# Quantising the first product's inputs: the first pass on ScalarE, the other two on VectorE, none on GpSimd; context loaded in halves, its two bf16 parts made in the next stage

**Profiler page.** The page is one execution under the profiler, slowest core; times in us unless marked ns, Lnnn a source line. Parts: engine busy times, 40 slices in busy tenths (PEclk is TensorE's granted clock), DMA queues, the critical chain, the costliest instruction groups (busy, mean ns, idle before and its releaser), DMA issues. The chain is left out here.

```text
span 1738.7 us, 27579 instructions
## 1 busy us (share of the span) xinstructions
PE 1557.3 (90%) x9560; PEld 930.5 (54%) x9560; DVE 1199.9 (69%) x2221; ACT 1075.7 (62%) x1922; POOL 1014.5 (58%) x702
## 2 busy tenths in 40 slices
PE   2798999999999999689789999999977889999778
PEld 0375666666666653335555555555423767675333
DVE  7446678787877787773566767676654577779664
ACT  1338878777788774331487877777771376657251
POOL 6627758667677664443466776577642266646261
PEclk9899999999999999899999999999998999999888
DMA  3214456465554455500145543554351156556510
GB/s 121 115 62 102 110 128 147 92 152 139 105 143 98 104 126 113 209 0 21 83 109 134 137 122 89 135 136 95 82 125 66 47 127 148 109 109 130 154 80 25
DMA packets 245610, 188.30 MB, mean 108 GB/s; under 512 B 23728, under 2 KB 237104, under 8 KB 238304
## 3 DMA queue, kind: packets, MB, share of 16 engines
q1 hardware_dynamic: 236624, 146.17, 36.0%
q10 hardware_dynamic: 8848, 40.37, 7.2%
HBM read 76.35 MB, written 1.05 MB: 45 GB/s over the span
## 5 line engine op out<-in xcount | busy, mean ns | idle before, releaser
L1035 POOL TENSOR_TENSOR l1x_probs<-l1x_exp,l1x_probs 128x768 bf16<-128x768 f32 x128 | 233.5, 1828 | 101.5 <-ACT l1x_probs L747 101.3
L1035 POOL TENSOR_TENSOR l2x_probs<-l2x_exp,l2x_probs 128x512 bf16<-128x512 f32 x128 | 163.7, 1282 | 128.4 <-ACT l2x_probs L747 128.4
L739 ACT ACTIVATE l1x_exp<-psum,l1x_exp_bias,l1x_q_scale 128x768 f32<-128x768 f32 x128 | 126.6, 989 | 118.7 <-DVE l1x_exp_bias L926 117.5
L31 PE MATMUL psum<-round_weights_hi,context_T_hi 128*128 128x256 bf16 (+1 forms) x640 | 172.2, 269 | 10.8 <-PEq L1577 6.1
L33 PE MATMUL psum<-round_weights_hi,context_T_lo 128*128 128x256 bf16 (+1 forms) x640 | 172.2, 269 | 0.0
L32 PE MATMUL psum<-round_weights_lo,context_T_hi 128*128 128x256 bf16 (+1 forms) x640 | 172.1, 269 | 0.0
L1040 POOL TENSOR_TENSOR round_weights_lo<-round_weights,round_weights_hi 128x1024 bf16<-128x1024 f32 (+1 forms) x60 | 124.3, 2076 | 70.7 <-ACT round_weights_hi L780 70.7
L1035 POOL TENSOR_TENSOR l3x_probs<-l3x_exp,l3x_probs 128x768 bf16<-128x768 f32 x64 | 116.5, 1824 | 75.5 <-ACT l3x_probs L747 75.5
L739 ACT ACTIVATE l2x_exp<-l2x_exp,l2x_exp_bias 128x512 f32<-128x512 f32 x128 | 91.8, 717 | 96.0 <-DVE l2x_exp_bias L918 94.7
L747 ACT ACTIVATE l1x_probs<-l1x_exp 128x768 bf16<-128x768 f32 x128 | 136.7, 1068 | 1.0
L924 DVE TENSOR_REDUCE l1x_score_max<-psum 128x1 f32<-128x768 f32 x128 | 121.8, 952 | 15.1 <-PE psum L33 14.9
(11 more groups left out here) (375 smaller groups left out, 4787.2 us busy)
## 6 DMA issues: line engine op xcount, KB each, us to landing
l1x_pT<-l1x_prob_blocks SPq DMA_DIRECT2D x504, 96.0 KB, 2.3
l2x_pT<-l2x_prob_blocks SPq DMA_DIRECT2D x504, 64.0 KB, 2.0
l3x_pT<-l3x_prob_blocks SPq DMA_DIRECT2D x248, 96.0 KB, 2.3
round_weights<-l_qkv_dram ACTq DMA_DIRECT2D x12, 1536.0 KB, 6.9
l1x_wo_raw<-l_wo_dram ACTq DMA_DIRECT2D x7, 1024.0 KB, 4.7
l2x_wo_raw<-l_wo_dram ACTq DMA_DIRECT2D x7, 1024.0 KB, 5.5
round_weights<-l_qkv_dram SPq DMA_DIRECT2D x4, 1536.0 KB, 10.2
l3f_w_raw<-l_w_dram SPq DMA_DIRECT2D x6, 1024.0 KB, 13.8
```

The costliest lines, as they stand in the source:

```text
L31: pe.matmul(out, lh, rh, start=first, stop=False)
L739: act.activation(E[:], E[:] if self.rope else c.ps[:, lo:hi], ACT.Exp, bias=self.bias[:, i:i + 1], scale=scale, accum_out=self.sums[:, i:i ...
L1035: pool.tensor_tensor(low, self.E[u % 3][:], high, ALU.subtract).then_inc(self.p_lo, 1)
```

**Starting point.**

| | us |
|---|---|
| median of 3 runs | 1742.48 (1740.25 to 1743.17) |
| the profiled execution | 1740.48, span 1738.7 |
| busy: TensorE | 1557.3 (90%) |
| busy: VectorE | 1199.9 (69%) |
| busy: ScalarE | 1075.7 (62%) |
| busy: GpSimd | 1014.5 (58%) |
| first stage ends, in the profiled execution | 48.96 |
| second stage's last write of x ends | 97.64 |

**Task.**

```python
def fake_quant(x, scale, zp):
    q = jnp.clip(jnp.round(x / s + z), 0.0, 255.0)
    return (q - z) * s

q1 = fake_quant(x1, x1_scale, x1_zp)   # x1: the normalised state
q2 = fake_quant(x2, x2_scale, x2_zp)   # x2: the context
return jnp.matmul(q1, q2)
...
# the feed-forward of layer 0 that follows it
base = jnp.einsum('bsi,oi->bso', x, W_org)
q = jnp.einsum('bi,ki->bk', x.mean(axis=1), Wq)
coeffs = jax.nn.softmax(scores, axis=-1)
h = jnp.einsum('bsi,eir->bser', x, lora_down)
delta = jnp.einsum('be,bser,ero->bso', coeffs, h, lora_up)
```

**Modification.** ScalarE does the first pass of every quantised tile: a multiplication by the inverse scale, an addition of the zero point, and a floor at zero (Relu). VectorE does the other two on all twelve tiles: minimum with 255 together with the addition of the rounding constant, and the subtraction of it with the shift by 128. The small scalar terms are made ahead of the normalisation. The context is loaded in two halves, and the first batch's product follows its own column sum on TensorE. The high and low parts of the transposed context are made in the second stage, on ScalarE behind its weights and on GpSimd behind its weights, so the loaded transposed context stays in its buffer until the second stage ends.

```diff
@@ -170,27 +170,25 @@
         self.wait_lo(eng, DC)
 
 
-def setup_and_quant_product(nc, core, a):
+def setup_and_quant_product(nc, core, a, ctxT_raw):
 
     c = core
     KT = SC // P
-    BY_VECTOR = 5
     ln = LayerNorm(c, turn=False)
-    loaded_x, loaded_small, loaded_ctx, loaded_ctxT = (c.sem(n) for n in (
-        "loaded_x", "loaded_small", "loaded_ctx", "loaded_ctxT"))
-    ident_steps, gates_done, ctxT_hi, ctxT_lo = (c.sem(n) for n in (
-        "ident_steps", "gates_done", "ctxT_hi_done", "ctxT_lo_done"))
+    loaded_x, loaded_small, loaded_ctxT = (c.sem(n) for n in ("loaded_x", "loaded_small", "loaded_ctxT"))
+    loaded_ctx = [c.sem(f"loaded_ctx{half}") for half in range(NB)]
+    ident_steps, gates_done, q1_floored, q2_floored = (c.sem(n) for n in (
+        "ident_steps", "gates_done", "q1_floored", "q2_floored"))
     q1_done, q1_turned, q1T_done = (c.sem(n) for n in ("q1_done", "q1_turned", "q1T_done"))
     q2_done, colsum_done, colsum_saved, prod_done = (c.sem(n) for n in (
         "q2_done", "colsum_done", "colsum_saved", "prod_done"))
-    inv_done, q2_done_pool, q2_chain = (c.sem(n) for n in ("inv_done", "q2_done_pool", "q2_chain"))
+    inv_done = c.sem("inv_done")
     with ExitStack() as st:
         ctx_nat = c.sb("context_rows", [P, NB * KT, D], ctx=st)
-        ctxT_raw = c.sb("context_T_raw", [P, DC, NB * SC], ctx=st)
         q1 = c.sb("q1", [P, NT, D], BF16, st)
         q2 = c.sb("q2", [P, NB * KT, D], BF16, st)
         q1T = c.sb("q1_T", [P, DC, TOK], BF16, st)
-        q1f = c.sb("q1_float", [P, D], F32, st)
+        q1f = c.sb("q1_float", [P, NT, D], F32, st)
         q2f = c.sb("q2_float", [P, NB * KT, D], F32, st)
         qs = c.sb("quant_scalars_in", [P, 4], F32, st)
         inv = c.sb("quant_inverse_scales", [P, 2], F32, st)
@@ -203,13 +201,6 @@
         tmp = c.sb("l0x_sum", [P, NT, D], F32, st)
         gin = c.sb("gates_in", [P, 8], F32, st)
 
-        def quantise_context(eng, link, k, done):
-
-            v = q2f[:, k, :]
-            link(eng.tensor_scalar(v, ctx_nat[:, k, :], inv[:, 1:2], qs[:, 3:4], ALU.mult, ALU.add))
-            link(eng.tensor_scalar(v, v, 0.0, 255.0, ALU.max, ALU.min))
-            eng.tensor_scalar(q2[:, k, :], v, ROUND, -ROUND - 128.0, ALU.add, ALU.add).then_inc(done, 1)
-
         with nc.Block() as block:
 
             @block.sync
@@ -217,7 +208,9 @@
                 sp.dma_start(c.x[:], a["x"]).then_inc(loaded_x, 16)
                 sp.dma_start(gin[:], a["gates"]).then_inc(loaded_small, 16)
                 sp.dma_start(qs[:], a["quant"]).then_inc(loaded_small, 16)
-                sp.dma_start(ctx_nat[:], a["context"]).then_inc(loaded_ctx, 16)
+                for half in range(NB):
+                    tiles = slice(half * KT, (half + 1) * KT)
+                    sp.dma_start(ctx_nat[:, tiles, :], a["context"][:, tiles, :]).then_inc(loaded_ctx[half], 16)
                 sp.dma_start(ctxT_raw[:], a["context_T"]).then_inc(loaded_ctxT, 16)
 
             @block.gpsimd
@@ -232,31 +225,21 @@
                 pool.wait_ge(ident_steps, 5)
                 pool.tensor_copy(c.ident16[:], c.ident[:]).then_inc(ident_steps, 1)
                 ln.gpsimd(pool)
-                pool.wait_ge(loaded_ctx, 16)
-                pool.wait_ge(loaded_small, 32)
-                pool.wait_ge(inv_done, 1)
-                steps = count(1)
-
-                def pool_link(ins):
-                    n = next(steps)
-                    ins.then_inc(q2_chain, 1)
-                    pool.wait_ge(q2_chain, n)
-
-                for k in range(BY_VECTOR, NB * KT):
-                    quantise_context(pool, pool_link, k, q2_done_pool)
-                for d in range(DC):
-                    pool.wait_ge(ctxT_hi, d + 1)
-                    pool.tensor_tensor(c.ctxT[1][:, d, :], ctxT_raw[:, d, :], c.ctxT[0][:, d, :],
-                                       ALU.subtract).then_inc(ctxT_lo, 1)
 
             @block.scalar
             def _(act):
                 act.wait_ge(loaded_small, 32)
                 act.activation(c.gates[:], gin[:], ACT.Tanh).then_inc(gates_done, 1)
-                for d in range(DC):
-                    if d == 0:
-                        act.wait_ge(loaded_ctxT, 16)
-                    act.activation(c.ctxT[0][:, d, :], ctxT_raw[:, d, :], ACT.Copy).then_inc(ctxT_hi, 1)
+                act.wait_ge(inv_done, 1)
+                for t in range(NT):
+                    ln.wait_normed(act, t + 1)
+                    act.activation(q1f[:, t, :], c.xn[:, t, :], ACT.Relu, bias=qs[:, 1:2], scale=inv[:, 0:1])\
+                       .then_inc(q1_floored, 1)
+                for k in range(NB * KT):
+                    if k % KT == 0:
+                        act.wait_ge(loaded_ctx[k // KT], 16)
+                    act.activation(q2f[:, k, :], ctx_nat[:, k, :], ACT.Relu, bias=qs[:, 3:4], scale=inv[:, 1:2])\
+                       .then_inc(q2_floored, 1)
                 for d in range(DC):
                     act.wait_ge(q1_turned, d + 1)
                     act.activation(q1T[:, d, :], c.bank(d), ACT.Copy).then_inc(q1T_done, 1)
@@ -264,29 +247,25 @@
             @block.vector
             def _(dve):
                 link = Chain(dve, c)
+                dve.wait_ge(loaded_small, 32)
+                dve.reciprocal(inv[:], qs[:, 0:4:2]).then_inc(inv_done, 1)
+                link(dve.tensor_scalar(cz[:], qs[:, 1:4:2], -1.0, 128.0, ALU.mult, ALU.add))
+                link(dve.tensor_scalar(kcc[:], cz[:, 0:1], cz[:, 1:2], float(SC), ALU.mult, ALU.mult))
                 dve.wait_ge(loaded_x, 16)
                 ln.vector_norm(dve)
-                dve.wait_ge(loaded_small, 32)
-                dve.reciprocal(inv[:], qs[:, 0:4:2]).then_inc(inv_done, 1)
-                dve.wait_ge(inv_done, 1)
-                link(dve.tensor_scalar(cz[:], qs[:, 1:4:2], -1.0, 128.0, ALU.mult, ALU.add))
-                link(dve.tensor_scalar(kcc[:], cz[:, 0:1], cz[:, 1:2], float(SC), ALU.mult, ALU.mult))
                 dve.wait_ge(gates_done, 1)
                 link(dve.tensor_scalar(gss[:], qs[:, 0:1], qs[:, 2:3], c.gates[:, 0:1], ALU.mult, ALU.mult))
-
-
                 for t in range(NT):
-                    ln.wait_normed(dve, t + 1)
-                    link(dve.tensor_scalar(q1f[:], c.xn[:, t, :], inv[:, 0:1], qs[:, 1:2], ALU.mult, ALU.add))
-                    link(dve.tensor_scalar(q1f[:], q1f[:], 0.0, 255.0, ALU.max, ALU.min))
-                    link(dve.tensor_scalar(q1f[:], q1f[:], ROUND, -ROUND, ALU.add, ALU.add))
-                    dve.tensor_scalar(q1[:, t, :], q1f[:], -128.0, 0.0, ALU.add, ALU.add,
+                    dve.wait_ge(q1_floored, t + 1)
+                    link(dve.tensor_scalar(q1f[:, t, :], q1f[:, t, :], 255.0, ROUND, ALU.min, ALU.add))
+                    dve.tensor_scalar(q1[:, t, :], q1f[:, t, :], -ROUND - 128.0, 0.0, ALU.add, ALU.add,
                                       accum_out=rs[:, t:t + 1]).then_inc(q1_done, 1)
-                    dve.wait_ge(q1_done, t + 1)
-                    link(dve.tensor_scalar(rs2[:, t:t + 1], rs[:, t:t + 1], cz[:, 1:2], None, ALU.mult))
-                dve.wait_ge(loaded_ctx, 16)
-                for k in range(BY_VECTOR):
-                    quantise_context(dve, link, k, q2_done)
+                for k in range(NB * KT):
+                    dve.wait_ge(q2_floored, k + 1)
+                    link(dve.tensor_scalar(q2f[:, k, :], q2f[:, k, :], 255.0, ROUND, ALU.min, ALU.add))
+                    dve.tensor_scalar(q2[:, k, :], q2f[:, k, :], -ROUND - 128.0, None, ALU.add).then_inc(q2_done, 1)
+                dve.wait_ge(q1_done, NT)
+                link(dve.tensor_scalar(rs2[:], rs[:], cz[:, 1:2], None, ALU.mult))
                 for b in range(NB):
                     dve.wait_ge(colsum_done, b + 1)
                     dve.tensor_scalar(csb[:, b, :], c.bank(4 + b), cz[:, 0:1], kcc[:, 0:1],
@@ -311,18 +290,17 @@
                     last.then_inc(q1_turned, 1)
                 for b in range(NB):
                     for k in range(KT):
-                        n = b * KT + k
-                        by_vector = n < BY_VECTOR
-                        pe.wait_ge(q2_done if by_vector else q2_done_pool, n + 1 - (0 if by_vector else BY_VECTOR))
+                        pe.wait_ge(q2_done, b * KT + k + 1)
                         last = pe.matmul(c.bank(4 + b), c.ones16[:], q2[:, b * KT + k, :],
                                          start=k == 0, stop=k == KT - 1)
                     last.then_inc(colsum_done, 1)
-                pe.wait_ge(q1T_done, DC)
-                for t in range(NT):
-                    for k in range(KT):
-                        last = pe.matmul(c.bank(t), q1T[:, k, t * P:(t + 1) * P], q2[:, (t // 2) * KT + k, :],
-                                         start=k == 0, stop=k == KT - 1)
-                    last.then_inc(prod_done, 1)
+                    if b == 0:
+                        pe.wait_ge(q1T_done, DC)
```

(20 more changed lines are left out.)

**Forecast.** VectorE was taken to bound the first stage, which would end near 34.0 instead of 48.96 us, a gain of 15.0 with nothing given back later: 1742.5 - 15.0 = 1727.5 us, range 1722 to 1733.

**Effect.** Run time went down by 1.3%.

| | median us | runs |
|---|---|---|
| before, first comparison | 1741.49 | 4 (1740.25 to 1743.17) |
| after, first comparison | 1719.32 | 4 (1715.33 to 1722.09) |
| before, later, on another chip | 1738.78 | 7 (1735.34 to 1741.06) |
| after, on that chip | 1720.0 | 4 (1718.28 to 1724.4) |

The ratio is 0.987 in the first comparison (95% interval 0.9848 to 0.9893) and 0.9889 in the second (0.9867 to 0.9912). The kernel is faster by 22.2 us in the one and by 18.8 us in the other. The first profiled execution of the kernel after took 1715.33 us, 4 us less than its median; what it shows of the later stages has to be read with that in mind.

A forecast was written before the change was run, and what follows sets the result against it.

The forecast's parts named there:

- quantising: First stage, VectorE: starts at about 12.8 us, four x tiles take 4.8 and eight context tiles 6.9, ending at 24.5.
- the term that the sum left at nothing: Stages from the third on: the sum, 1742.5 - 15.0, held no gain or loss for them.
- VectorE bounds the stage, and its passes run at their short size alone: First stage: VectorE sets the pace, and with GpSimd out its remaining passes take 0.43 us, where the last pass averaged 1201 ns.
- the tail behind the last tile: End of the first stage: left at about 9.5 us, with eight closing operations of 0.75 each behind the second column sum.
- nothing is given back: Second stage: moved context parts take 8.1 us on GpSimd, h differences end at 81.4, TensorE needs them near 86.5: 5 slack.
- The rival that would have ended slower: Second stage: moved parts wholly on the path and four coefficient waits, 20 us against 15, about 1747.5; chance of slower 0.02.

**Why the prediction was wrong.**

The forecast was 1727.5 us (1722 to 1733), 15.0 us less than before. Measured were 1719.3 and a gain of 22.2 us, and 18.8 us when it was measured again. The direction, the place of the gain and its mechanism held. In the part that the change touches three terms were mis-sized, and they partly cancel by luck: quantising 1.3 us too long, the tail behind it 1.8 too long, and 1.5 us given back in the second stage where nothing was expected, so 16.6 us in place of 15.0. That alone would have stayed in the range, also with the median of before at 1741.5 in the comparison where the sum began from 1742.5: 1724.9 us. What put the time outside it is the term that the sum left at nothing, the stages from the third on: 5.6 us in the first comparison.

**Main cause: VectorE's quantising fell from 26.99 to 10.65 us.** The first stage therefore ends 18.06 us earlier (30.90 against 48.96). Two halves make this up. With the whole change but all passes kept on VectorE, GpSimd out of the stage, it ended 8.99 us earlier; the pass given to ScalarE and the fewer passes left brought the other 9.07. The first half is mostly one thing: GpSimd's four differences of 128x1024 for the context's low part each held a VectorE pass that takes 0.43 to 0.54 us for 2.2 to 2.3. Moving only the context's parts to the next stage took 7.27 us off the first stage and 6.1 us off the whole; putting four such pieces back beside the new code added 7.4 us to the stage, 6.2 of it in the long passes, and 4.3 to the whole.

**Right: VectorE bounds the stage, and its passes run at their short size alone.** 0.42 and 0.43 us a pass were measured where 0.43 was assumed. The estimate for the whole chain was still too long: x tiles take 1.07 us each, not 1.2, and context tiles 0.80, not 0.86, as a tile's first pass starts about 0.1 us ahead of the recorded end of the last tile's. It also began at 12.55, not at 12.8. The quantising ended at 23.20, not at 24.5: 1.3 us missed.

**Wrong size: the tail behind the last tile.** It was left at 9.5 us and is 7.70. Before, VectorE waited in it for the second column sum and for the first product (timeline of the kernel before, VectorE):

```profile
41.30 0.81 DVE L292 TENSOR_SCALAR q_column_terms<-psum,quant_centres,quant_constant_term 128x512 f32<-128x512 f32 x1 [1.26 <-PE psum L317]
...
43.08 0.75 DVE L297 SCALAR_TENSOR_TENSOR l0x_sum<-psum,q_row_terms,q_column_terms 128x512 f32<-128x512 f32 x1 [0.97 <-PE psum L323]
```

In the first execution of the kernel after both waits are gone, and the tail is VectorE's own operations back to back. The first wait hangs on who makes the last tiles. Before, three matmuls of the second column sum, whose tiles GpSimd had long made, queued behind VectorE's last tile (four matmuls in 1.89 us); now only one is left when the last tile comes. With only the context's parts moved, GpSimd still made those tiles, and both waits stayed at 1.26 and 0.97 us. With the new passes but the context loaded whole and both sums first, the first wait was gone and 0.78 of the second stayed, in a tail of 8.6. So the halves and the order bring at most 0.8 of the 1.95 us. Even that isn't theirs for certain, because TensorE's pace differed. In the first execution of after its matmuls of the tail start 0.22 us apart. In the kernel before, until 42.8 us, and in the kernel with both sums first, until 27.4 us, they start 0.43 apart, the spacing that they have in the second stage where 0.50 of the clock is granted (the profile's row reads 1.00 here). In the second execution of the kernel after, the first half's product began at the spacing of 0.43 too; VectorE then waited 0.42 us for the second column sum, and the tail was 8.2.

**Wrong: "nothing is given back" in the second stage.** The moved parts were expected to fit ahead of TensorE's first read of the low parts of h, the feed-forward's inner values, with 5 us to spare. The slack was there: h's last difference ends 4.3 us before TensorE reads it, although four coefficient operations on VectorE were held up, to 1.06, 1.22, 2.04 and 2.06 us from about 0.17 each. But 1.5 us were given back elsewhere. About 0.4 went at the change of stages (VectorE idle for 0.66 us in place of 0.30). The other 1.1 came with TensorE's clock. The view by window of TensorE, kernel before, from the fall of its clock to the end of the stage's work:

```profile
49.70:66.80 17.10, 9.20 (x32) 0.50 0.74 292
66.80:77.00 10.20, 10.20 (x51) 1.00 0.00 0
```

The same for the kernel after:

```profile
27.50:51.40 23.90, 11.48 (x38) 0.50 0.53 210
51.40:61.50 10.10, 10.10 (x49) 1.00 0.00 0
```

Half clock (1.2 GHz) lasts to 66.8 before and to 51.4 after. The unbroken run of matmuls begins at 63.76 and at 46.08 (a lead of 17.7 us), so 3.0 us of it are at half clock before and 5.3 after; 2.3 us more at half clock cost half of that, 1.1 us. In both kernels the clock had fallen while TensorE stood idle between the stages, 9.57 us after the change. The Trainium skill, "TensorE: Matmul & The Clock Gate", section "What's actually happening", says that the throttled state is the default and that activity releases it; this trace agrees, with 0.50 granted through the sparse start of the stage and 1.00 from 51.4 us on, inside the dense run.

**Wrong, and what put the time outside the range: the later stages were taken as fixed.** In the profiled execution of the kernel after, the stages from the third on took 8.5 us less than before. In the next profiled execution of the same kernel they took the same as before, to 0.1 us (a lead of 15.99 us where they begin, 16.0 at the end). The lead moves mainly where one of the two traces is at half clock and the other is not, and stays flat over 370 us where both are at full clock. From the third stage on TensorE was at half clock for 122.2 us in the kernel before, for 109.1 in the first execution of after and for 126.0 in the second. A stretch at half clock can cost at most half its length, so the first two differ by up to 6.6 us for its length alone; the other 2 of the 8.5 us aren't accounted for. With the start delayed so that the third stage began where it did before, one trace still took 4.4 us less than before behind that point (109.7 us at half clock), while the median of ten executions was 1.2 us above before. So the later stages differ by several us from one execution to the next, and no gain that lasts is shown in them.

What the touched part is worth is 16.0 to 16.6 us, by the traces at the start of the third stage. The 5.6 us on top of it in the first comparison (its interval, 18.6 to 26.5 us, lies above 16.6), and 2.8 over the second execution's own 15.99, are put down to the clock's stretches by argument; for the medians no run shows it. Why those fell as they did in each execution isn't settled. An earlier start can't be ruled out as something that shifts their odds: the gains by the medians exceeded the lead of their own traces at the third stage by 0, 0, 2.0, 2.8, 5.4 and 5.6 us in six comparisons and fell short of it by 1.3 in the one with the late start.

**The rival that would have ended slower**, the moved parts wholly on the path of the second stage, didn't happen: 8.38 us of GpSimd work fitted into its idle time there.

**What to carry to other kernels.**

Before moving work between engines, look in the timeline for passes of one shape that take several times their usual size, and for what GpSimd does at that moment: here a 0.43 us VectorE pass took 2.2 us beside each large GpSimd piece, and moving those pieces to a stage where VectorE mostly works from PSUM or waits took 7.3 of the 18.1 us off the first stage. Price a chain by the spacing of its starts and not by the durations, and price a tail by what each of its waits was for. Where one execution differs from the next by several us in untouched stages, set the two traces against each other instruction by instruction and read the change's worth where the touched part ends, beside the medians.

**What the runs showed of the hardware.**

- VectorE waited for GpSimd, whole piece by whole piece, though not with every operation. Beside GpSimd's 128x1024 differences VectorE's `TENSOR_SCALAR` and `COPY` from and to SBUF took 1.06 to 2.3 us, even copies of 64x8 elements (2.04 and 2.06, usually 0.16), and a two-input `TENSOR_TENSOR` of 128x16 took 1.22 (usually 0.18). A `RECIPROCAL` of 128x2 took its usual 0.17 in the same stretch, and differences that read PSUM took their usual 0.69 beside a GpSimd piece of 4.07. The Trainium skill, "SBUF — State Buffer", section "SBUF: two separate sides", says that a port pair is shared by the two as an exclusive lock held for the whole instruction, which concerns VectorE's two-port modes and its operations with two SBUF inputs. The trace agrees in that the held passes took about as long as one GpSimd piece (2.0 to 2.3 us) and those that read PSUM weren't held; which mode VectorE's passes ran in, no run here shows.
- Beside GpSimd's one-input passes of 128x512 (0.77 to 2.2 us) VectorE's passes of 0.43 took at most 0.88, about twice their size. By that section of the Trainium skill a pass would be blocked for the whole GpSimd instruction; here it wasn't, and the measurement decides.
- Two executions of one kernel, on a single core, differed by 9.1 us (1715.3 and 1724.4), 8.5 of it from the third stage on, where TensorE was at half clock for 109.1 us in the one and for 126.0 in the other.
